# A gated linear attention layer with an 8-bit FFN: the order of VectorE's work in an attention slot, and FFN blocks moved into the last slot

## The edit

Four things. The first four blocks of the FFN's first product, and ScalarE's Silu over them, are done in slot 15, through the banks pb, between its scores and PV; the tile sets vtm and Eb are laid out alternately, so that their output lies over vtm0 and Eb0, and VectorE's pass over the FFN's first input moves from slot 15 to slot 14. On VectorE pev of half 0 goes ahead of the input's eviction. The copy of k's transpose, khtm, moves from ScalarE to VectorE, with one of the slot's dequantisations ahead of it and one behind. The last chunk is normalised, added and stored in two halves.

```diff
+NF = 4
+for _i in range(NF):
+    FILL[NCH - 1][3 + _i] = [("F", _i)]
...
-    vtm = [sb(f"vtm{i}", [128, D], BF16) for i in range(2)]
-    ebase = at[0]
-    Eb = [sb(f"Eb{i}", [128, KSL, EST], BF16) for i in range(2)]
+    hbase = ebase = at[0]
+    vtm, Eb = [], []
+    for i in range(2):
+        vtm.append(sb(f"vtm{i}", [128, D], BF16))
+        Eb.append(sb(f"Eb{i}", [128, KSL, EST], BF16))
...
     sync_ffn
             for c in range(4 * g, 4 * g + 4):
+                if c == NCH - 1:
+                    break
...
+        for h in range(2):
+            e.wait_ge(s_out, NCH + h)
+            e.dma_start(out=out[L * (NCH - 1):L * NCH, 512 * h:512 * (h + 1)],
+                        in_=fo[1][:, 512 * h:512 * (h + 1)]).then_inc(d_o[1], 16)
...
     tensor_block
+        if kd == "F":
+            tensor_f1(e, 0, idx, bank)
+            return
...
+    def tensor_f1(e, g, n, bank):
+        fx = fxn2[g % 2]
+        if g == 0 and n % 8 == 0:
+            e.wait_ge(d_w1[n // 8], 16)
+        for k in range(KSL):
+            if n == 0:
+                e.wait_ge(s_fx, KSL * g + k + 1)
+            c0 = 8192 * (n // 8) + 1024 * k + 128 * (n % 8)
+            ins = e.matmul(bank, fw1[:, c0:c0 + 128],
+                           fx[:, 512 * k:512 * (k + 1)], start=(k == 0),
+                           stop=(k == KSL - 1), skip_group_check=True)
+        ins.then_inc(s_f1, 1)
...
     tensor_ffn
-            for n in range(32):
+            for n in range(NF if g == 0 else 0, 32):
                 N = 32 * g + n
-                if N == 2:
+                if N == NF + 2:
                     tensor_block(e, ("O", 2 * NCH - 2))
                     tensor_block(e, ("O", 2 * NCH - 1))
...
-                if N == 12:
+                if N == NF + 10:
                     tensor_x2T(e, NCH - 1)
...
     vector_slot
+        vector_pe(e, s, 0)
         for c in XT[s]:
             vector_xnf(e, c)
-        vector_pe(e, s, 0)
         fill(3)
         if s:
             vector_x2f(e, s - 1)
         vector_pe(e, s, 1)
-        dequant(2)
+        dequant(1)
+        if s + 1 < NCH:
+            e.wait_ge(s_tk, s + 1)
+            if s:
+                e.wait_ge(s_sa, s)
+            e.tensor_copy(out=khtm[:, :], in_=tbb[:, :]).then_inc(s_kh, 1)
+        dequant(3)
         if s + 1 < NCH:
             vector_state(e, s)
-        if s == 15:
+        if s == NCH - 2:
             vector_fx(e, 0)
...
     scalar_block
+        if kd == "F":
+            if idx == 0:
+                e.wait_ge(s_S, NCH - 1)
+                e.wait_ge(s_PV, 2 * NCH - 2)
+            e.wait_ge(s_f1, idx + 1)
+            e.activation(out=fh[:, 512 * idx:512 * (idx + 1)], in_=bank, func=AF.Silu,
+                         bias=b1col[:, idx:idx + 1]).then_inc(s_silu, 1)
...
     scalar_slot
-        if s + 1 < NCH:
-            e.wait_ge(s_tk, s + 1)
-            e.activation(out=khtm[:, :], in_=tbb[:, :], func=AF.Identity).then_inc(s_kh, 1)
...
     scalar_out (vector_ffn's addition alike)
+        for h in range(1 if c < NCH - 1 else 2):
+            fs = slice(0, D) if c < NCH - 1 else slice(512 * h, 512 * (h + 1))
+            e.activation(out=fo[b][:, fs], in_=ft[b][:, fs], func=AF.Identity,
```

More of the change, by code:

```diff
@@ L151, in build @@
     wK, wR, wM, wV = (sb(n, [128, KSL * D], BF16) for n in ("wK", "wR", "wM", "wV"))
-    hbase = at[0]
-    vtm = [sb(f"vtm{i}", [128, D], BF16) for i in range(2)]
-    ebase = at[0]
-    Eb = [sb(f"Eb{i}", [128, KSL, EST], BF16) for i in range(2)]
+    hbase = ebase = at[0]
[3 more added lines that the diff above has]
+        Eb.append(sb(f"Eb{i}", [128, KSL, EST], BF16))
     ktil = sb("ktil", [128, KSL, 320], BF16)
@@ L280, in build @@
     s_id, s_out = sem("s_id"), sem("s_out")
-    s_free = {"Z": s_sp, "K": s_k, "R": s_re, "V": s_v, "O": s_u}
+    s_free = {"Z": s_sp, "K": s_k, "R": s_re, "V": s_v, "O": s_u, "F": s_silu}
+    s_mm["F"] = s_f1
     def sync_prog(e):
@@ L443, in sync_ffn @@
                     u_load(e, c + 3)
-        for b in range(2):
-            e.wait_ge(d_o[b], 16 * 8)
+        for h in range(2):
+            e.wait_ge(s_out, NCH + h)
+            e.dma_start(out=out[L * (NCH - 1):L * NCH, 512 * h:512 * (h + 1)],
+                        in_=fo[1][:, 512 * h:512 * (h + 1)]).then_inc(d_o[1], 16)
+        e.wait_ge(d_o[0], 16 * 8)
+        e.wait_ge(d_o[1], 16 * 9)
     def tensor_prog(e):
@@ L661, in tensor_ffn @@
         for g in range(4):
-            fx = fxn2[g % 2]
-            for n in range(32):
+            for n in range(NF if g == 0 else 0, 32):
                 N = 32 * g + n
-                if N == 2:
+                if N == NF + 2:
                     tensor_block(e, ("O", 2 * NCH - 2))
@@ L668, in tensor_ffn @@
                     e.wait_ge(s_y, 2 * NCH)
-                if N == 12:
+                if N == NF + 10:
                     tensor_x2T(e, NCH - 1)
-                if N >= 3:
+                if N >= NF + 3:
                     e.wait_ge(s_silu, N - 2)
[L673 to L682, removed]
+                tensor_f1(e, g, n, f1b[(N - NF) % 3])
             if g == 0:
@@ L948, in vector_ffn @@
                 vector_fx(e, c // 4 + 1)
-            e.wait_ge(s_id, c + 1)
             e.wait_ge(d_mi[q], 16 * (c // 3 + 1))
-            e.tensor_add(out=fo[b][:, :], in0=fo[b][:, :], in1=fu[q][:, :]).then_inc(s_out, 1)
+            for h in range(1 if c < NCH - 1 else 2):
+                fs = slice(0, D) if c < NCH - 1 else slice(512 * h, 512 * (h + 1))
+                e.wait_ge(s_id, c + 1 + h)
+                e.tensor_add(out=fo[b][:, fs], in0=fo[b][:, fs], in1=fu[q][:, fs]).then_inc(s_out, 1)
     def scalar_prog(e):
@@ L1065, in scalar_ffn @@
                     e.wait_ge(s_f2, 8 * g)
-                if n == 0 and g == 0:
+                if n == NF and g == 0:
                     e.wait_ge(s_PV, 2 * NCH)
                     e.wait_ge(s_r0, 2 * NCH)
-                if n == 9 and g == 0:
+                if n == NF + 7 and g == 0:
                     scalar_x2(e, NCH - 1)
                 e.activation(out=fh[:, 512 * n:512 * (n + 1)],
-                             in_=f1b[(32 * g + n) % 3], func=AF.Silu,
+                             in_=f1b[(32 * g + n - NF) % 3], func=AF.Silu,
                              bias=b1col[:, n:n + 1]).then_inc(s_silu, 1)
@@ L1084, in scalar_out @@
             e.wait_ge(d_o[b], 16 * (c // 2))
-        e.activation(out=fo[b][:, :], in_=ft[b][:, :], func=AF.Identity,
-                     scale=rs[:, 4 * b + 1:4 * b + 2],
-                     bias=rs[:, 4 * b + 3:4 * b + 4]).then_inc(s_id, 1)
+        for h in range(1 if c < NCH - 1 else 2):
+            fs = slice(0, D) if c < NCH - 1 else slice(512 * h, 512 * (h + 1))
+            e.activation(out=fo[b][:, fs], in_=ft[b][:, fs], func=AF.Identity,
+                         scale=rs[:, 4 * b + 1:4 * b + 2],
+                         bias=rs[:, 4 * b + 3:4 * b + 4]).then_inc(s_id, 1)
     def gpsimd_prog(e):
```

## The program it belongs to

```
x = x + layernorm(attn(layernorm(x)))
x = x + layernorm(ffn(layernorm(x)))

attn(x): xn = layernorm(x) * ln_g + ln_b
  w = sigmoid(xn @ Wx @ Ww + bw); k = xn @ Wk; v = xn @ Wv; r = sigmoid(xn @ Wr)
  per head (16 heads of 64): state = (1 - w_t) * state + k_t v_t^T;  out_t = r_t @ state
  return out @ Wo
ffn(x): h = layernorm(x) * gamma + beta
  w1, w2 = (q - 128) * scale            # int32 codes, one scale per 128 rows
  return x + 0.5 * (silu(h @ w1 + b1) @ w2 + b2)     # 1024 -> 4096 -> 1024
```

## The kernel as it stood

| | before |
|---|---|
| median time, 3 runs | 980.9 us |
| profiled execution, time | 981.05 us |
| its span (slowest core) | 979.5 us |
| TensorE matmul busy | 888.2 us (91%) |
| VectorE busy | 435.5 us (44%) |
| ScalarE busy | 381.7 us (39%) |
| GpSimd busy | 270.1 us (28%) |
| fo<-ft on ScalarE, 128x1024, x16 | mean 1241 ns |

### Profiler output for the unedited kernel

How to read it: one execution, slowest core, us unless ns; L and a number is a source line. 1 busy time by engine, 2 the same in 40 slices (tenths; PEclk the granted TensorE clock), 3 DMA queues, 4 the chain that set the end, 5 groups by cost and what they waited for, 6 DMA issues and landing times.

```text
span 979.5 us, 18387 instructions; the slowest of 8 cores (972.8 to 979.5 us)
## 1 busy us (share of the span) xinstructions
PE 888.2 (91%) x6280; PEld 470.6 (48%) x6280; DVE 435.5 (44%) x852; ACT 381.7 (39%) x609; POOL 270.1 (28%) x309
## 2 busy tenths in 40 slices
PE   2788299999999999999968999999999999999996
PEld 1256145666566555556534444444444444444442
DVE  5330376777777787766665343210132003310122
ACT  0236146575756656665732430134112430133111
POOL 2263432333333333322220004420042102420041
PEclk9999679999999999999977999999999999999998
DMA  8999733545554444437967991230021301210011
GB/s 225 326 312 235 266 128 125 173 153 157 167 169 153 151 157 150 149 109 245 266 232 247 307 294 48 86 87 1 1 87 43 86 1 43 86 43 1 1 65 43
DMA packets 56390, 137.60 MB, mean 140 GB/s; under 512 B 21962, under 2 KB 22090, under 8 KB 55148
## 3 DMA queue, kind: packets, MB, share of 16 engines
q1 hardware_dynamic: 56236, 136.29, 44.1%
q0 software_dynamic: 64, 0.13, 0.1%
HBM read 102.98 MB, written 33.69 MB: 140 GB/s over the span
## 4 chain that ended last, share of the span: by engine, by line
PE 62%; DVE 17%; DMA 9%; issue 5%; ACT 3%; POOL 1%; SPq 1%; DVEq 1%; ACTq 0%; POOLq 0%
PE pb L698 23%; PE up L679 15%; PE op L679 7%; PE pb L504 6%; PE pb L533 6%; DMA wsp<-Wo 3%; DVE xn_fm L763 3%; DVE ktil L793 2%; DVE bn L843 2%; DVE xr L838 2%; DVE pev L803 2%; DMA wsp<-Wk 2%; DMA wsp<-Wr 1%; PE up L560 1%; DMA wsp<-Wv 1%
## 5 line engine op out<-in xcount | busy, mean ns | idle before, releaser
L698 PE MATMUL pb<-fw,fh 128*128 128x512 bf16 x1024 | 221.7, 379 | 0.0
L679 PE MATMUL up<-fxn,fw 128*128 128x512 bf16 x688 | 157.7, 383 | 2.0 <-DVE fxn L922 2.0
L698 PEld LDWEIGHTS pb<-fw,fh 128*128 128x128 bf16 x1024 | 100.2, 98 | 120.8
L935 DVE SCALAR_TENSOR_TENSOR ft<-pb,ft 128x512 f32<-128x512 f32 x32 | 22.1, 691 | 242.3 <-PE pb L698 242.3
L679 PEld LDWEIGHTS up<-fxn,fw 128*128 128x128 bf16 x688 | 67.7, 98 | 84.5 <-issue 5.0
L1071 ACT ACTIVATE fh<-up,b1col 128x512 bf16<-128x512 f32 x86 | 59.1, 688 | 102.0 <-PE up L679 102.0
L1085 ACT ACTIVATE fo<-ft,rs 128x1024 f32<-128x1024 f32 x16 | 19.9, 1241 | 181.9 <-POOL rs L1198 181.9
L679 PE MATMUL op<-fxn,fw 128*128 128x512 bf16 x336 | 79.4, 379 | 0.0
L1014 ACT ACTIVATE Eb<-up 128x454 bf16<-128x454 f32 x128 | 63.1, 548 | 35.1 <-PE up L545 35.1
L1188 POOL TENSOR_SCALAR rs<-mv 128x1 f32<-128x1 f32 x16 | 4.1, 255 | 247.2 <-DVE mv L945 247.2
L533 PE MATMUL pb<-xn_fm,wR 128*128 128x256 bf16 x512 | 62.3, 277 | 0.0
(11 more groups left out here) (104 smaller groups left out, 1175.9 us busy)
## 6 DMA issues: line engine op xcount, KB each, us to landing
dqi<-q SPq DMA_DIRECT2D x58, 512.0 KB, 5.4
w_d<-dqw SPq DMA_DIRECT2D x48, 256.0 KB, 2.7
xb<-x SPq DMA_DIRECT2D x16, 512.0 KB, 3.9
xr<-x SPq DMA_DIRECT2D x16, 512.0 KB, 4.7
u_d<-xr SPq DMA_DIRECT2D x16, 512.0 KB, 6.0
fw<-w_d SPq DMA_DIRECT2D x4, 2048.0 KB, 11.6
fu<-u_d SPq DMA_DIRECT2D x16, 512.0 KB, 4.3
out<-fo SPq DMA_DIRECT2D x16, 512.0 KB, 2.9
```

The source lines that it names most:

```text
L679: ins = e.matmul(f1b[N % 3], fw1[:, c0:c0 + 128], fx[:, 512 * k:512 * (k + 1)], start=(k == 0), stop=(k == KSL - 1), skip_group_check=True)
L698: ins = e.matmul(pb[i % 4], fh[:, 512 * k + 128 * j:512 * k + 128 * (j + 1)], fw2[:, D * k + 512 * hf:D * k + 512 * (hf + 1)], start=(k == ...
L935: e.scalar_tensor_tensor(out=tl, in0=pb[i % 4], scalar=0.5, op0=ALU.mult, in1=tl, op1=ALU.add).then_inc(s_t, 1)
```

## Forecast, written ahead of the run

TensorE was taken as nearly full in the attention slots, waiting only for pev and khtm. Savings 11 + 2 + 4 + 4.5 + 0.9 = 22.4 us, 21 after new waits, gave 960 us, 8 in 10 between 953 and 969.

## Timing with the edit

The edit saved 2.9% of the run time.

The kernel takes 952.36 us (median of 4 runs, 950.56 to 953.76) against 981.42 us before, measured beside it: a ratio of 0.9707, 95% interval 0.9692 to 0.9721, so 27 to 30 us less.

A forecast was written before the change was run, and what follows sets the result against it.

The forecast's parts named there:

- VectorE's order in the slot: Slots 1 to 11: pev ahead of the input eviction removes TensorE's 1.0 us wait per slot, 11 us in all.
- new waits: Second half of the slots, pev closely behind the eviction: a little given back, taking the sum from 22.4 to 21 us.
- the case in which the time was to end on the other side: VectorE becomes late for TensorE by over 2 us in every slot: about 986 us; slower given 0.03.
- the copy of k's transpose: Attention slots: khtm copied on VectorE, not queued behind ScalarE's exponentials, removes about 4 of 7.0 us of TensorE waits.
- the last slot: Four FFN blocks lengthen it by 4 to 5 us and the blocks cost that much less behind; 4.5 us saved.
- The end: Last chunk: ScalarE's 1.24 us pass and VectorE's addition overlap by halves, saving about 0.9 us.
- Slot 0: The 10.3 us wait there contains the same 2.1 us eviction, so about 2 us more saved.
- the weights have room left: FFN's second half starts earlier against the weight transfers, which were seen with room left; no time counted.

## Afterwards

### Why the forecast had the direction right and the time too long

**The main cause of the gain was named rightly: VectorE's order in the slot.** Before, pev (VectorE's masked copy of the scores, which TensorE's PV matmuls need) stood behind an input eviction of 2.1 us that nothing was waiting for, and TensorE idled about 1 us in each of slots 1 to 11. With only that order put back, the new kernel took 964.3 us where about 951.0 was to be expected: 13 us of the 29. By the lengths of the slots it is 11.6 us. The forecast had 11 + 2 for it, less 1.4 us for new waits: the same 11.6. It looked for these new waits at the second half's pev; they came at the next transpose into the eviction's bank, 11 times 0.2 us. That VectorE would become late for TensorE in every slot, the case in which the time was to end on the other side, did not happen: in slots 1 to 11 the new kernel's TensorE does not wait for pev at all.

The forecast's terms were thus 13 - 1.4 for the order, 4 for the copy of k's transpose, 4.5 for the last slot and 0.9 for the end, 21.0 us. Measured are 11.6, 6.0, 8.7 and 0.9, in all 27.2. The last slot is 4.2 us of the 6.2 missing, the copy 2.0.

**Slot 0: 2 us forecast, 2.35 measured.** With the order put back 2.0 of them return. The rest of the long wait there (7.8 us still) is VectorE's: in program order pev stands behind a dequantisation whose data are not there yet.

**The copy of k's transpose (khtm): about 4 us forecast, 5 to 6 measured.** With the copy on ScalarE again, TensorE waits 6.9 us in eight times for it instead of 2.0 in two, the slots are 6.0 us longer in all, and the kernel takes 956.98 us. The copy itself is also shorter on VectorE, 0.69 against 1.02 us. The Trainium skill ("VectorE: DVE Perf Modes", section on the TRN2 errata) gives, from PSUM to SBUF, 120 cycles plus the elements divided by a mode's factor for VectorE and 172 plus the same for ScalarE. For 1024 bf16 elements that is an estimate of 0.66 us (factor 2, 0.96 GHz) and 1.00 us (factor 1, 1.2 GHz); these rows agree within about 5%.

**The step that failed: the last slot, into which four FFN blocks were put.** The forecast said that "the slot gets longer by some 4 to 5 us, and the blocks cost that much less behind it", and counted 4.5 us saved. It was 8.7: the slot is no longer than before (24.25 against 24.19 us), and the way from it to the second product takes 52.25 us instead of 61.03. The 4.5 was not worked out either: of the blocks' 6.9 us at full clock, a slot longer by 4 to 5 leaves 2 to 3.

First, the slot. The kernel with only the four blocks left out of the slot takes 958.29 us, and its slot 22.03: the blocks make it 2.2 us longer, not 4 to 5. TensorE had idled there for 8.27 us of 24.40 on the slowest core. Of these, 6.32 were waits for VectorE's pev and ScalarE's exponentials, and the blocks filled 5.0 of them; 1.32 us of idle time are left. The blocks in the slot, on the slowest core (start us, us, instruction):
```profile
489.79 1.89 PE L681 MATMUL pb<-fxn,fw 128*128 128x512 bf16 x8
...
492.42 1.90 PE L681 MATMUL pb<-fxn,fw 128*128 128x512 bf16 x8
...
497.89 3.26 PE L681 MATMUL pb<-fxn,fw 128*128 128x512 bf16 x8
...
501.77 1.90 PE L681 MATMUL pb<-fxn,fw 128*128 128x512 bf16 x8
```
Three ran at full clock, one mostly at half (granted clock 0.58). The forecast had named the slot's mean granted clock of 0.72 and the double price at half clock. A mean over a stretch that is half idle is no price for work that will fill the idle half.

Second, two savings had no term in the sum. VectorE's pass over the FFN's first input moved to slot 14, and TensorE's wait of 1.95 us for it at the slot's end is gone, also in the kernel without the blocks (at most 0.33 us there). That the slot is as long as before is a coincidence: this wait went, and the blocks' 2.2 us came. And the FFN's first two blocks behind the slot, which had run at 5.70 us for sixteen matmuls as the clock came up, now take 3.62. So the 8.8 us saved behind the slot are the four blocks' 6.9 and 1.9 of a higher clock.

Leaving the blocks out alone shows the shares: from the start of slot 15 to the second product it is then 82.52 us, against 76.50 with them and 85.19 before. So 6.0 us is the blocks', and 2.7 the rest, most of it that wait. The moved pass was not undone by itself.

The clock is not what made the blocks worth it. With the blocks computed in the slot for nothing and again behind it, the granted clock behind the slot is 1.00 as in the new kernel, yet the time is 958.76 us, no better than the 958.29 without any: the clock gave back 1.3 us behind the slot, and the blocks cost 2.1 in it. The Trainium skill ("TensorE: Matmul & The Clock Gate", section "What's actually happening") says that "the default state is throttled, and activity releases the throttle". The rows agree: the granted clock is 0.71 in the slot and 0.97 behind it before, 0.84 and 1.00 after.

**The end: 0.9 us forecast, 0.91 measured.** From the last matmul to the end it is 8.82 us instead of 9.73. In halves, ScalarE's pass and VectorE's addition overlap; this part was not undone by itself.

**The forecast that the weights have room left held by a little.** Nothing waits in the second product, which takes 386.94 us in both kernels. But on the slowest core the last dequantised weight tile is ready at 561.3 us, and the matmul that needs it comes 31 matmuls of 0.216 us after 555.76, at 562.4: 1.1 us later (2.3 to 5.2 on the other cores). Before, the same margin was 10.8 us (578.7 against 582.83 + 6.7).

### What to carry to other kernels

Where the bottleneck engine waits a little in every turn of a loop, look at what the engine it waits for does just before, and move ahead of it whatever the bottleneck needs first; an eviction that only the next turn needs can go behind, at the cost of its overhang (here 0.2 of 1.0 us). Work that is put into another stage's waits is to be priced by how much idle time there is and whose it is, not by the stage's mean clock; then add what the move takes off the first instructions behind it. And when one engine gets faster, work out its margin to the data that must be ready by then: here, on the slowest core, it went from 10.8 to 1.1 us.

### What the hardware showed that was not expected

The last slot with the four blocks in it has two lengths. In the new kernel it took 22.40 us on core 0 and 22.62 on core 4, and 23.93 to 24.33 on the other six. Over the four kernels that run blocks in it (the new one, the two with the order or the copy put back, the one with the blocks twice), it took 22.0 to 22.6 us on 13 of 32 cores, at a granted clock of 0.92 to 0.95, and 23.9 to 24.8 on 19, at 0.82 to 0.85; nothing lies between. Without the blocks it was 21.6 to 22.5 us on all eight. So the blocks cost the slot next to nothing where the clock holds, and about 2 us where it falls. The slot on core 0, to compare with the slowest core's above (24.33 us at 0.84); length, busy us by engine, granted clock, DMA share, GB/s:
```profile
473.38:495.78 22.40, 20.71 (x179) 10.13 (x177) 18.16 (x38) 10.49 (x17) 6.00 (x7) 0.93 0.68 229
```
On core 0 all four blocks ran at 1.89 to 1.90 us; on core 5 the third took 3.26. Both cores had the same wait before it, 1.31 and 1.32 us, so the wait alone does not decide it; what does is not shown. A difference of 2 us in this slot between single cores or executions is therefore not the change's. With the order or the copy put back, five of the eight cores had the short slot, and from slot 15 to the second product it took 74.5 and 74.6 us in the median instead of 76.50; those two are best compared by the slots that they change.
